# TensorE's program walks the schedule two slots at a time, with new slot times for the jobs

**Profiler page.** One profiled execution on the slowest core, in us unless ns is written; L12 is line 12 of the kernel. 1 busy time (PEld: TensorE's weight loads), 2 busy tenths in 40 slices (PEclk: granted clock), 3 DMA queues, 4 the chain that ended last, 5 costly groups with the idle time before them and its releaser, 6 DMA issues.

```text
span 549.4 us, 23650 instructions
## 1 busy us (share of the span) xinstructions
PE 483.0 (88%) x9075; PEld 327.8 (60%) x9075; DVE 416.6 (76%) x1468; ACT 437.2 (80%) x1226; POOL 180.8 (33%) x402
## 2 busy tenths in 40 slices
PE   1457789899999999999999999999999999999963
PEld 1335555566666666666666666666666666666652
DVE  4346677888888888888888898888888888886331
ACT  1322588888899998889898888999888988888843
POOL 6100012233333333333333333333333333233342
PEclk9998799999999999999999999999999999999966
DMA  2033333333333233333323333333333333210000
GB/s 67 29 112 103 94 118 101 101 100 96 103 106 109 87 96 110 110 99 109 102 85 113 102 95 107 110 98 93 101 110 108 102 94 109 87 46 13 12 10 28
DMA packets 59585, 49.10 MB, mean 89 GB/s; under 512 B 11090, under 2 KB 53330, under 8 KB 59474
## 3 DMA queue, kind: packets, MB, share of 16 engines
q1 hardware_dynamic: 53138, 46.81, 28.1%
q10 hardware_dynamic: 6336, 0.79, 0.9%
HBM read 30.02 MB, written 16.78 MB: 85 GB/s over the span
## 4 chain that ended last, share of the span: by engine, by line
PE 52%; DVE 24%; issue 11%; ACT 6%; DMA 3%; SPq 2%; POOL 1%; ACTq 1%; DVEq 0%; POOLq 0%
PE misc L778 21%; PE smax L778 12%; PE pvps L778 7%; DVE mx L728 5%; PE sexp L778 4%; DVE mx L735 4%; PE misc L908 2%; PE misc L924 2%; PE misc L872 2%; DVE onorm L763 2%; DVE mx L731 2%; DVE mx L723 1%; DVE mv L650 1%; ACT probs L598 1%; DVE mrest L751 1%
## 5 line engine op out<-in xcount | busy, mean ns | idle before, releaser
L598 ACT ACTIVATE probs<-sexp 128x512 f32<-128x512 f32 x320 | 191.9, 604 | 10.3 <-PE sexp L778 5.9
L778 PE MATMUL smax<-kd,qs 48*64 48x256 bf16 (+3 forms) x2048 | 126.9, 236 | 0.0
L778 PE MATMUL sexp<-qs,kd 51*64 51x256 bf16 (+3 forms) x2048 | 123.3, 231 | 0.0
L778 PE MATMUL pvps<-probs,vaug 128*32 128x256 f32 (+3 forms) x2048 | 96.1, 305 | 0.0
L723 DVE TENSOR_REDUCE mx<-smax 128x2 f32<-128x512 f32 x128 | 85.4, 667 | 11.3 <-PE smax L778 11.1
L395 POOL TENSOR_TENSOR rstd<-vare,neghalf 128x2 f32<-128x2 f32 x128 | 88.9, 695 | 10.0
L778 PE MATMUL sexp<-identb,mask 64*64 64x256 bf16 (+1 forms) x640 | 87.8, 271 | 4.9 <-ACT probs L598 1.9
L778 PE MATMUL smax<-mask,identb 64*64 64x256 bf16 (+1 forms) x640 | 88.8, 274 | 3.5 <-DMA qs<-spill 3.5
L778 PEld LDWEIGHTS sexp<-qs,kd 51*64 51x64 bf16 x2048 | 86.2, 108 | 0.0
L778 PEld LDWEIGHTS smax<-kd,qs 48*64 48x64 bf16 x2048 | 85.5, 110 | 0.5
L728 DVE TENSOR_REDUCE mx<-smax 128x2 f32<-128x384 f32 x128 | 70.4, 550 | 16.1 <-PE smax L778 16.0
(11 more groups left out here) (106 smaller groups left out, 1025.5 us busy)
## 6 DMA issues: line engine op xcount, KB each, us to landing
spill<-parts SPq DMA_DIRECT2D x32, 384.0 KB, 2.7
kd<-spill SPq DMA_DIRECT2D x64, 96.0 KB
qs<-spill SPq DMA_DIRECT2D x64, 96.0 KB
xin<-in_L_attn_x_dram SPq DMA_DIRECT2D x32, 128.0 KB, 2.5
kd<-spill SPq DMA_DIRECT2D x64, 64.0 KB
qs<-spill SPq DMA_DIRECT2D x64, 64.0 KB
out_dram<-outb SPq DMA_DIRECT2D x32, 128.0 KB, 1.9
kd<-spill SPq DMA_DIRECT2D x64, 32.0 KB
```

The lines of the kernel that those rows point to most:

```text
L598: nc.scalar.activation(probs[b.two][:, n, :], sexp[n % 2][:, :], ACT.Exp, scale=float(DK) ** -0.5).then_inc(exp_done, 1)
L778: return nc.tensor.matmul(dst, lhsT, rhs, start=start, stop=stop, skip_group_check=True)
```

**Timings so far.**

| What | Value |
|---|---|
| median of 3 runs | 549.31 us (548.17 to 551.5) |
| profiled execution | 551.2 us, span 549.4 us, mean granted TensorE clock 0.972 |
| PE matmuls busy | 483.0 us (88%) |
| PE weight loads busy | 327.8 us (60%) |
| ScalarE (ACT) busy | 437.2 us (80%) |
| VectorE (DVE) busy | 416.6 us (76%) |
| GpSimd (POOL) busy | 180.8 us (33%) |
| chain of waits, by engine | PE 52%, DVE 24%, issue 11%, ACT 6% |

**Reference program.**

```python
def attn(x, w_qkv, w_o):
    Q, K, V = jnp.einsum('bsm,qhkm->qbhsk', x, w_qkv)
    scores = jnp.einsum('bhsk,bhtk->bhst', Q, K) / jnp.sqrt(d_k)
    scores = jnp.where(causal, scores, -jnp.inf)
    probs = jax.nn.softmax(scores, axis=-1)
    attn = jnp.einsum('bhst,bhtk->bhsk', probs, V)
    return jnp.einsum('bsd,md->bsm', concat_heads(attn), w_o)

def ffn(x, Wq, routers, leaf_keys, leaf_values, Wout_w, Wout_b):
    gate = jax.nn.sigmoid((x @ Wq.T) @ routers.T)      # 255 inner nodes
    leaf_prob = product_along_each_path(gate)          # 256 leaves, 8 levels
    return (leaf_prob @ leaf_values) @ Wout_w.T + Wout_b

x = x + layernorm(attn(layernorm(x), ...))
x = x + layernorm(ffn(layernorm(x), ...))
```

**Change tried.** PE's program goes over six pairs of slots in place of twelve slots. In a pair it does the misc jobs of both slots, then the score units of both, then the parts of the weighted sum of both. The body of each is what it was, indented once more. The programs of the other engines still go slot by slot. The times of most jobs are new; the store of a batch is at 94 in place of 98, so that the outer loop has 39 passes in place of 40.

```diff
-J_XT = 9
-J_QK, T_QK_REST, T_QK_MID, T_QK_LOW, T_SPILL, T_STACK = 11, 12, 13, 14, 16, 19
-J_V = 27
-T_MAX = 28
-T_MSPLIT = 38
-J_M, T_MROWS = 41, 42
-T_EXP = 46
-T_PV = (50, 53, 56, 59)
-T_ORAW = 60
+J_XT = 10
+J_QK, T_QK_REST, T_QK_MID, T_QK_LOW, T_SPILL, T_STACK = 13, 14, 15, 16, 17, 20
+J_V = 24
+T_MAX = 30
+T_MSPLIT = 40
+J_M, T_MROWS = 44, 45
+T_EXP = 48
+T_PV = (52, 55, 58, 61)
+T_ORAW = 62
 J_O = 64
-J_OT, J_Y = 66, 68
-T_LN2_STATS, T_LN2_NORM, T_X1 = 68, 70, 69
-T_LN3_STATS = 71
-J_X1T, J_Z = 72, 79
-T_TREE = 79
-J_LPT, J_RET = 86, 94
-T_LN4_STATS, T_LN4_NORM, T_OUT, T_STORE = 94, 96, 96, 98
+J_OT, J_Y = 69, 71
+T_LN2_STATS, T_LN2_NORM, T_X1 = 71, 73, 72
+T_LN3_STATS = 74
+J_X1T, J_Z = 77, 79
+T_TREE = 80
+J_LPT, J_RET = 86, 90
+T_LN4_STATS, T_LN4_NORM, T_OUT, T_STORE = 90, 92, 92, 94
...
             for st in steps():
-                for slot in range(SLOTS):
-                    bank = misc[slot % 2]
-                    if any(st.batch(slot, t) for t in MISC_JOBS):
...
+                for first_slot in range(0, SLOTS, 2):
+                    both = (first_slot, first_slot + 1)
+                    for slot in both:
+                        bank = misc[slot % 2]
+                        if any(st.batch(slot, t) for t in MISC_JOBS):
...
-                    for n in range(UNITS):
+                    for slot in both:
+                        for n in range(UNITS):
...
-                    for j in range(4):
-                        b = st.batch(slot, T_PV[j])
+                    for slot in both:
+                        for j in range(4):
+                            b = st.batch(slot, T_PV[j])
```

More of the change, by code:

```diff
@@ L855, in _ @@
             for st in steps():
-                for slot in range(SLOTS):
-                    bank = misc[slot % 2]
-                    if any(st.batch(slot, t) for t in MISC_JOBS):
-                        for before in range(slot - 2, slot - SLOTS - 1, -2):
-                            t = next((t for t in MISC_JOBS if (t - before) % SLOTS == 0), None)
-                            b = t and st.batch(before, t)
-                            if b:
[L864 to L946, removed]
-                    for n in range(UNITS):
[L950 to L970, removed]
-                                last_exp = exp_scores(SE, be, *block)
-                        if bm:
-                            last_max.then_inc(smax_ps, 1)
-                        if be:
-                            last_exp.then_inc(sexp_ps, 1)
-                    for j in range(4):
-                        b = st.batch(slot, T_PV[j])
-                        if b:
-                            half, strips = j // 2, range(0, 1) if j % 2 == 0 else range(1, STRIPS)
-                            pe.wait_ge(exp_done, b.count(UNITS, GROUP_UNITS * half + (2 if j % 2 == 0 else GROUP_UNITS)))
-                            if j == 0:
-                                pe.wait_ge(v_ready, b.count(1, 1))
-                                if b.has(1):
-                                    pe.wait_ge(oraw_ready, b.count(1, 0))
-                            for strip in strips:
-                                for q in range(4):
-                                    n, at = PROBS_AT[4 * half + q, strip]
-                                    last = mm(pvps[32 * q:32 * q + 32, 256 * half + STRIP * strip:256 * half + 256],
-                                              vaug[b.four][:, strip, 4 * half + q, :],
-                                              probs[b.two][:, n, at:at + SEQ - STRIP * strip],
-                                              strip == 0, strip == STRIPS - 1)
-                            last.then_inc(pv_ps, 1)
@@ new lines, in _ @@
+                for first_slot in range(0, SLOTS, 2):
[3 more added lines that the diff above has]
+                        if any(st.batch(slot, t) for t in MISC_JOBS):
+                            for before in range(slot - 2, slot - SLOTS - 1, -2):
+                                t = next((t for t in MISC_JOBS if (t - before) % SLOTS == 0), None)
+                                b = t and st.batch(before, t)
+                                if b:
+                                    read, per, plus = misc_read[t]
+                                    pe.wait_ge(read, b.count(per, plus))
+                                    break
+                        b = st.batch(slot, J_XT)
+                        if b:
+                            pe.wait_ge(xn_ready, b.count(2, 2))
+                            for t in range(2):
+                                last = nc.tensor.transpose(bank[:, 128 * t:128 * t + 128], xn[b.two][:, t, :], ident[:, :])
+                            last.then_inc(xT_ps, 1)
+                        b = st.batch(slot, J_QK)
+                        if b:
+                            pe.wait_ge(xT_ready, b.count(1, 1))
+                            for j in range(2):
+                                last = mm(bank[:, 256 * j:256 * j + 256], wqk[:, j, :], xT[b.two][:, :], True, True)
+                            last.then_inc(qk_ps, 1)
+                        b = st.batch(slot, J_V)
+                        if b:
+                            pe.wait_ge(xT_ready, b.count(1, 1))
+                            for strip in range(STRIPS):
+                                for ab in range(2):
+                                    last = mm(bank[64 - 64 * ab:128 - 64 * ab, STRIP * strip:STRIP * strip + STRIP],
+                                              xT[b.two][:, STRIP * strip:STRIP * strip + STRIP],
+                                              wT[:, W_V, 64 * ab:64 * ab + 64], True, True)
+                            last.then_inc(v_ps, 1)
+                        b = st.batch(slot, J_M)
+                        if b:
+                            pe.wait_ge(m_step, b.count(4, 4))
+                            nc.tensor.transpose(m_view(slot), mparts[b.two][:, :, :].rearrange("p j m -> p (j m)"),
+                                                identb[:, :]).then_inc(m_ps, 1)
+                        b = st.batch(slot, J_O)
+                        if b:
+                            pe.wait_ge(oraw_ready, b.count(1, 1))
+                            for t in range(2):
+                                for half in range(2):
+                                    last = nc.tensor.transpose(bank[:, 256 * t + 128 * half:256 * t + 128 * half + 128],
+                                                               oraw[b.two][:, 256 * half + 128 * t:256 * half + 128 * t + 128],
+                                                               ident[:, :])
+                            last.then_inc(o_ps, 1)
+                        b = st.batch(slot, J_OT)
+                        if b:
+                            pe.wait_ge(onorm_ready, b.count(1, 1))
+                            for t in range(2):
+                                last = nc.tensor.transpose(bank[:, 128 * t:128 * t + 128],
+                                                           onorm[b.two][:, t, :, :].rearrange("p h d -> p (h d)"), ident[:, :])
+                            last.then_inc(oT_ps, 1)
+                        b = st.batch(slot, J_Y)
+                        if b:
+                            pe.wait_ge(oT_ready, b.count(1, 1))
+                            if not b.has(1):
+                                pe.wait_ge(w_ready, 2)
+                            for t in range(2):
+                                last = mm(bank[:, 128 * t:128 * t + 128], oT[b.two][:, 128 * t:128 * t + 128],
+                                          woc[:, :], True, True)
+                            last.then_inc(y_ps, 1)
+                        b = st.batch(slot, J_X1T)
+                        if b:
+                            pe.wait_ge(x1_ready, b.count(1, 1))
+                            for t in range(2):
+                                last = nc.tensor.transpose(bank[:, 128 * t:128 * t + 128], x1[b.four][:, t, :], ident[:, :])
+                            last.then_inc(x1T_ps, 1)
+                        b = st.batch(slot, J_Z)
+                        if b:
+                            pe.wait_ge(x1T_ready, b.count(1, 1))
+                            for t in range(2):
+                                last = mm(bank[:, GATES * t:GATES * t + GATES], x1T[b.two][:, 128 * t:128 * t + 128],
+                                          wg[:, :], True, True)
+                            last.then_inc(z_ps, 1)
+                        b = st.batch(slot, J_LPT)
+                        if b:
+                            pe.wait_ge(tree_step, b.count(TREE, TREE))
+                            for t in range(2):
+                                nc.tensor.transpose(bank[:, 256 * t:256 * t + 128], tree[b.two][:, t, HALF:2 * HALF], ident[:, :])
+                                last = nc.tensor.transpose(bank[:, 256 * t + 128:256 * t + 256], right[b.two][:, t, :], ident[:, :])
+                            last.then_inc(lpT_ps, 1)
```

(53 more changed lines are left out.)

**Predicted.** PE, ACT and DVE were all taken as close to their limit, with no batch below ACT's 13.4 us. Of 33 us of ACT waits 18 would go, plus 3 for the shorter pipeline: 528 us, range 508 to 552.

**After the run.** Slower: a run takes 34.4% more time than it did.

The changed kernel takes 740.29 us (median of 4 runs, 739.05 to 741.02) against 550.4 us for the kernel before in the same comparison. The ratio is 1.344, with a 95% interval of 1.340 to 1.348: it is a third slower. The times of the experiments further down are medians of all their runs, while their ratios come from the runs in the fast state alone, whose medians are 648.7 us for the new times in the old order, 666.2 us for the misc jobs no longer paired, and 614.7 us for the new times with onorm first.

What follows compares the result with a forecast made beforehand.

Steps and rivals of the forecast that it cites:

- 18 us of ACT's idle time: ACT ahead of the copy of oT: the part of 33 us counted on to go, with DVE at 85%.
- 3 us for a pipeline four slots shorter: Whole pipeline: four slots shorter, an estimated 3 us saved.
- Nearly all of ACT's idle time has one name: ACT's copy of oT waits for PE's transpose: 33.2 us over 32 batches, 1.04 us each, would go if nothing replaced it.
- The change puts the transpose five slots behind: PE's transpose for oT waits for DVE's onorm, two slots behind the job onorm reads; the change makes it five.
- 0.8 us of PE a batch: PE weight loads before mask loads: half the score units follow another directly, saving 0.8 us a batch, so PE keeps up.
- The rival that was named: A pair's second misc job delays ACT's first exponential 0.35 us: 67 us less 33 saved, about 583 us; slower in all 0.16.

**Why the prediction was wrong.**

The forecast was 528 us, from 550: 18 us of ACT's idle time and 3 us for a pipeline four slots shorter. The kernel took 740. The forecast had the shorter work of PE right in size, and the sum and its sign wrong. No run shows the 3 us by themselves.

**The main cause.** PE goes through its program in order and stands still at misc jobs whose bank or input another engine has not yet dealt with. This idle time grew from 0.55 to 5.35 us a batch, and 99.7 us of the 101.1 us in the stretch looked at stand ahead of misc jobs. The new times are the larger part. In the old order, slot by slot, they cost 102 us (650.0 us against 548.4), with one wait of 2.3 us a batch: the splitting of the row maxima and the low part of q and k now share a slot with onorm (VectorE's division of the weighted sum, which it reads from a misc bank) and go ahead of it, as a row maximum did before, while PE already stands at the next job of that bank. With onorm at the head of its slot and the order still slot by slot, the new times took 616.4 us, so its place is 34 of the 102 us there; the other 68 were not taken apart (the longest waits left there are for the copies of the maxima and for ScalarE's reading of u). The pairing with the old times cost 45 us (593.8 us). Together they cost about 43 us more than the sum, and the waits say why: two misc jobs in a row leave no score unit to cover the reading in between. With misc jobs and score units alternating again, and the weighted sums still paired, the changed kernel took 669.8 us. Two moves of reading or issuing code inside a slot, with pairing and times as they are, gave back 115 us of the 190: onorm to the head of VectorE's slot (740.3 to 683.9 us), then ScalarE's issue of two copies behind its copy of oT (to 625.2 us). What makes up the rest was read from the waits for ScalarE's readings and copies (u, lpT, y) and was not tried singly.

**"Nearly all of ACT's idle time has one name", 33 us that could go.** This step failed first. The prediction counted the 33.2 us that ACT stood idle ahead of the copy of oT as time that an earlier transpose by PE could give back, since the row put them down to that transpose. The timeline of before shows what ACT did just then:

```profile
296.82 0.27 ACT L438 ACTIVATE mrows<-misc 96x128 bf16<-96x128 bf16 x1
297.20 0.60 ACT L598 ACTIVATE probs<-sexp 128x512 f32<-128x512 f32 x1
297.20 1.53 ACTq L527 DMA_DIRECT2D qs<-mrows  x2
298.83 0.38 ACT L438 ACTIVATE oT<-misc 128x256 f32<-128x256 f32 x1 [1.04 <-PE misc L908]
```

ACT was issuing two DMAs, 1.53 us from 297.20 to 298.73, and the copy followed 0.10 us later. PE's transpose had ended at 298.56, so an earlier transpose alone could win nothing there:

```profile
298.15 0.41 PE L908 MATMUL misc<-ident,onorm 128*128 128x128 f32 x2 [0.23 <-DVE onorm L763]
```

A DMA being issued does not count as busy, so work that stays appeared as a wait that could go. After the change 0.99 us a batch still stand there, under the name "issue". When ACT's issue was moved behind the copy of oT (625.2 us), the idle time ahead of the copy went to nothing, and 0.77 us a batch stood behind the issue instead, ahead of the next exponential. With the issuing counted, ACT was at about 292 of 300 us (271.2 busy and 20 times 1.04), so while ACT issues these DMAs there was next to nothing to win.

**"The change puts the transpose five slots behind" the job that onorm reads.** The prediction took this distance for the end of the wait. True of the consumer of onorm, and beside the point: the sum had no term for PE's own waits for a bank, which stood only in the rival below. The prediction did not look for the next user of the bank that onorm reads. After the change that is the leaf-value product, two slots after the job that onorm reads, and it waited 2.45 us a batch (2.3 us in the old order). Before, the next user also came two slots after and waited 0.23 us; what had changed is the work that VectorE does ahead of onorm.

**"0.8 us of PE a batch" saved by fewer changes between kinds of work.** Right in size: at nearly equal granted clock (0.970 against 0.972) the pairing with the old times took PE's busy time from 483.0 to 460.1 us, 0.7 us in each of 32 batches. That the fewer changes are what did it was not tried singly; the idle time of the weight loads ahead of the mask loads, from which the prediction took its figure, fell from 1.65 to 1.14 us a batch. Time rose by 45 us all the same, because PE's idle time rose by 65.5 us (from 66.4 to 131.9). PE had less work, and longer waits for the readers of the banks.

**The rival that was named**, a second misc job ahead of the first score unit that holds up the exponentials, at 583 us, had the right direction and, for the pairing alone, nearly the right time (593.8 us). That its figure came so near is partly luck: it takes off 33 us that could not be saved. It missed the new times and the clock. Its chance, 0.16 together with every other way to be slower, was too small.

**The granted clock** was in no term. It fell from 0.972 to 0.878 as a mean, and PE's busy time, which the pairing alone shortens by 23 us, rose by 49 us, a quarter of the 190. The longest wait alone was not what held the clock down: with onorm at the head of its slot the mean stayed at 0.873, and it rose to 0.951 only when the wait for oT fell from 1.53 to 0.45 us a batch.

**What to carry to other kernels.**

When a schedule is moved in time, go through each buffer and ask who uses it next and what its last reader has to do first in its own program; the distance from a producer to its consumer does not answer that. Before idle time is counted as something to win, look in the timeline for a DMA that the same engine is issuing, since that is not counted as busy. Work grouped to make one engine quicker also takes away the work that covered the readings by others, so the next group should not begin with a job that needs a bank which this one has just filled.

**What the runs showed of the hardware.**

Issuing a DMA of the maxima holds ScalarE's queue 0.73 to 0.83 us, twice a batch, and where they stood in the slot decided 59 us (683.9 against 625.2 us).

One wait of TensorE of 2.45 us in the changed kernel, after it had worked at a granted clock of 1.00, was followed by 2.4 us at a mean of 0.80 and 2.3 us at 0.50, and then by 0.96. A projection of four 256-column matmuls after the wait took 1.48 us, against 1.13 us in the kernel before. 0.50 is the lower of the two levels, 1.2 GHz. The Trainium skill, TensorE: Matmul & The Clock Gate, Part 1, names these two levels as the states of the clock gate; the stretch at 0.50 agrees. The mean of 0.80 is a stretch with some of each: 1.00 from 417.2 to 418.2 us, 0.50 from 418.7 to 419.6 us.

The length of a wait did not decide by itself whether the clock fell. In the changed kernel, from 200 to 600 us, it was below 1.00 in the 5 us behind 5 of the 19 waits of 2.45 us, and behind 18 of the 19 waits of 1.5 to 1.6 us for oT. With the new times in the old order, 13 waits of 2.3 us in a row were each followed by 5 us at 1.00. Shortening a wait gave more than the wait only where the clock came back with it: of the 59 us of the last move 41 were matmul time, of the 56 us of the move of onorm only 8.
